# Window attention: the last three weighted sums of a step moved behind the next step's first two products of logits

**Trace summary.** One profiled execution on the slowest core, in us unless ns is written; L12 is line 12 of the kernel. 1 busy time (PEld: TensorE's weight loads), 2 busy tenths in 40 slices (PEclk: granted clock), 3 DMA queues, 4 the chain that ended last, 5 costly groups with the idle time before them and its releaser, 6 DMA issues. The chain is left out here.

```text
span 1375.7 us, 27785 instructions; the slowest of 8 cores (1370.7 to 1375.7 us)
## 1 busy us (share of the span) xinstructions
PE 1264.2 (92%) x10686; PEld 701.8 (51%) x10686; DVE 983.4 (71%) x1925; ACT 817.8 (59%) x1409; POOL 217.2 (16%) x267
## 2 busy tenths in 40 slices
PE   4499399999999999999887899999999999989999
PEld 2477267777777777777552133333333333323444
DVE  6388367777777777777546888989879798824673
ACT  3277176666666666666442066666666766677542
POOL 5222233232223232222035000000000000000000
PEclk9799699999999999999877599999999999999999
DMA  9547985756666665755035000000000000001000
GB/s 288 168 185 264 257 216 155 189 148 176 167 166 160 173 164 157 185 151 134 2 95 162 31 1 7 1 7 1 7 4 5 19 1 18 1 7 30 6 7 12
DMA packets 114694, 134.97 MB, mean 98 GB/s; under 512 B 24488, under 2 KB 112087, under 8 KB 113151
## 3 DMA queue, kind: packets, MB, share of 16 engines
q1 hardware_dynamic: 113554, 126.89, 33.9%
q10 hardware_dynamic: 1008, 6.31, 1.4%
HBM read 41.15 MB, written 24.49 MB: 48 GB/s over the span
## 5 line engine op out<-in xcount | busy, mean ns | idle before, releaser
L1656 DVE TENSOR_REDUCE maxima_of_parts<-max_ps 128x1 f32<-128x448 f32 x686 | 383.7, 617 | 52.1 <-PE max_ps L1514 45.1
L1712 ACT ACTIVATE weights<-s_ps 128x768 f32<-128x768 f32 (+1 forms) x400 | 308.7, 823 | 146.6 <-PE s_ps L1529 146.0
L995 DVE CUSTOM_DVE_ANT_1 minus_logits<-logits_ps,bias_table 128x784 f32<-128x784 f32 x196 | 189.9, 970 | 78.3 <-PE logits_ps L873 78.3
L1514 PE MATMUL max_ps<-k_stack,q_stack 96*128 96x448 bf16 (+1 forms) x728 | 237.0, 378 | 3.1 <-DVE maxima_of_parts L1656 3.0
L1100 ACT ACTIVATE probs<-minus_logits,minus_max 128x784 f32<-128x784 f32 x196 | 185.3, 945 | 86.1 <-DVE minus_max L995 86.1
L1529 PE MATMUL s_ps<-q_stack,k_stack 99*128 99x384 bf16 (+1 forms) x800 | 197.2, 333 | 6.8 <-ACT weights L1712 5.9
L1542 PE MATMUL sums_ps<-weights,values 128*32 128x384 f32 (+1 forms) x1600 | 175.3, 510 | 0.7 <-ACT weights L1712 0.3
L763 DVE COPY probs_turned<-turned_ps 128x512 f32<-128x512 f32 x196 | 135.2, 690 | 48.8 <-PE turned_ps L897 48.8
L897 PE MATMUL turned_ps<-identity_w,probs 128*128 128x128 f32 x1176 | 163.6, 275 | 1.3 <-ACT probs L1100 0.9
L1514 PEld LDWEIGHTS max_ps<-k_stack,q_stack 96*128 96x128 bf16 (+1 forms) x728 | 66.6, 97 | 170.0 <-DVE maxima_of_parts L1656 133.1
L897 PEld LDWEIGHTS turned_ps<-identity_w,probs 128*128 128x128 f32 x1176 | 133.7, 141 | 32.3 <-issue 23.7
(11 more groups left out here) (220 smaller groups left out, 1417.8 us busy)
## 6 DMA issues: line engine op xcount, KB each, us to landing
k_window_stack<-k_window_parts SPq DMA_DIRECT2D x294, 196.0 KB, 3.8
samp<-scratch_samples SPq DMA_DIRECT2D x46, 360.0 KB, 3.0
scratch_samples<-samples_sb SPq DMA_DIRECT2D x3, 3528.0 KB, 12.7
scratch_samples<-parts_then_samples SPq DMA_DIRECT2D x2, 3528.0 KB, 13.7
bias_table<-in_bias_table ACTq DMA_DIRECT2D x1, 5408.0 KB, 28.9
q_window_stack<-scratch_qw_parts SPq DMA_DIRECT2D x42, 112.0 KB, 3.6
k_stack<-w SPq DMA_DIRECT2D x42, 112.0 KB, 2.3
patch<-in_patches SPq DMA_DIRECT2D x3, 1152.0 KB
```

Source lines behind the costliest of these rows:

```text
L995: dve.tensor_tensor_reduce(out=logit[:, g].rearrange("p (h r c) -> p h r c", h=2, c=RS), in0=wide_bank("logits", n, g)[:, :, 0:HS].rearran ...
L1514: last = pe.matmul(bank[size * place_of:size * place_of + size, 0:ROWT], qs[u][0:KD, j, first:first + size], ks[u][0:KD, j, keys], start=T ...
L1656: dve.tensor_reduce(most[:, half, i, kc:kc + 1], bank[:, 0:ROWT], AX.X, ALU.max).then_inc(max_out, 1)
L1712: act.activation(prob[:, k % RING, :, 0:width], sps[s % 2][:, :, 0:width], ACT.Exp, scale=float(HC ** -0.5)).then_inc(weights_ok, 1)
```

**Timings so far.**

- three timed runs: 1379.53, 1429.83 and 1470.16 us, median 1429.83
- the profiled execution: 1377.52 us
- its span on the slowest core: 1375.7 us (all cores 1370.7 to 1375.7)
- TensorE matmuls busy: 1264.2 us, 92%
- VectorE busy: 983.4 us, 71%
- ScalarE busy: 817.8 us, 59%
- the stretch 320 to 400 us: TensorE, VectorE, ScalarE: 79.14, 60.22 and 54.51 of 80 us, granted clock 1.00

**Computes.**

```python
# per image: 49 windows of 64 queries, 8 heads of 16 channels, 784 sampled keys for each window
k = conv1x1(samp, Wk, bk); v = conv1x1(samp, Wv, bv)
attn = einsum('bwqc,bwcs->bwqs', wq * SCALE, k) + bias     # logits
attn = softmax(attn, axis=-1)                              # over the 784 samples
out = einsum('bwqs,bwcs->bwqc', attn, v)                   # weighted sums
x = x + conv1x1(out, Wp, bp)
```

**Change tried.** The sums of parts 4, 5 and 6 of a window leave the end of their step and run in the next step, after its first two products of logits and before the first turns. The buffers of copied parts go from three to five. On ScalarE the copy of four finished windows moves from the end of the step with `n % 4 == 0` to just after the first exponential of the following step. After the loop the last ones are done by themselves.

```diff
-        TURNED = 3
+        LATE = 4
+        TURNED = 5
...
                     logits(n, 0)
                     logits(n, 1)
+                    if n >= 2:
+                        for i in range(LATE, PARTS):
+                            weigh(n - 2, i)
                     if n:
                         turn(old, 0)
                         turn(old, 1)
...
                         weigh(old, 3)
                         turn(old, 5)
                         turn(old, 6)
-                        weigh(old, 4)
-                        weigh(old, 5)
-                        weigh(old, 6)
...
                     step(n)
+                for i in range(LATE, PARTS):
+                    weigh(NW - 2, i)
...
                     exps(n, 0)
+                    if n % END == 1 and n > 1:
+                        copy_weighted(n // END - 1)
...
                     exps(n, 3)
-                    if n % END == 0 and n:
-                        copy_weighted(n // END - 1)
...
                     step(n)
+                copy_weighted(len(groups) - 2)
```

**Estimate beforehand.** TensorE was taken to bound the windows' stage. From the profiled 1377.5 us, 47 steps x 0.43 us = 20 us came off (26 us with 0.55), giving 1357 us, range 1344 to 1371.

**Effect.** Change in run time: -1.5%.

Four runs of the changed kernel gave 1357.11 to 1360.08 us, median 1358.37. Its ratio to the kernel before is 0.9853, with a 95% interval of 0.9841 to 0.9866: 1.5% faster, and within the 2% bound. Some of the runs of before were disturbed on some cores (the four have a median of 1404.68 us); the ratio leaves those out, and the undisturbed ones (1378.89 and 1379.53 us) agree within 0.2% with the profiled execution of 1377.52 us that the forecast counted from.

What follows compares the result with a forecast made beforehand.

Steps and rivals of the forecast that it cites:

- the gain is the sums' wait and nothing else: Stage of the 49 windows: only the sums' waiting counted as gain, 47 steps x 0.43 us = 20 us.
- TensorE sets the pace of the windows: In a windows' step of about 9.86 us, TensorE's matmuls run nearly without a gap while VectorE and ScalarE idle.
- The last three sums wait for copies: At a step's end, the sums' loads take 1.02 us against 0.59 without waiting: 0.43 us lost, or 0.55 by idle time.
- Two products of logits take about 0.8 us and cover the last copy: At a step's end, logits from about 465.7 us fill TensorE's hole until the last copy ends at 466.47 us.
- Each change of kind on TensorE costs an issue gap: Slower case: gaps of 0.20 us before logits and 0.31 after, paid once more, cost 24 us; kernel about 1382 us.
- The five buffers put no copy behind the late sums: In the windows' steps, with five buffers of copied parts, no copy has to wait for the late sums; no size given.

**Why the prediction came close in its sum and failed in some of its steps.**

The forecast was 1357 us, from 20 us off an execution of 1377.5 us; four runs measured a median of 1358.37 us, 0.9853 of the time before. **The cause of 19 of the 22 us that the stage of the windows lost is one wait that went away.** At the end of each step (one window) TensorE turned the last parts of the probabilities, VectorE and ScalarE copied them, and the sums of these parts stood next in TensorE's own order. The sums' weight loads took 1.02 us where 0.59 us would do. After the change the next step's logits run while the copies do, and the loads take 0.59 us. That is 0.43 us a step, 47 times, 20 us. The proof that it was the copies: with the order left as it was and the copies of the last two parts cut from 0.69 and 0.60 us to 0.29 and 0.28 us (128 of their 512 columns), the kernel came to 0.9852 of the time before and the stage from 499 to 480 us; with the same cut made in the new order the step stayed at 9.40 us.

That the total came out near the forecast's 20 us is in part luck. The step that failed is that the gain is the sums' wait and nothing else: the stage lost 22 us, as TensorE also waited for VectorE in a place to which the sum gave nothing (last item). Against that, in the profile after, the slowest core began the stage late. Two variants of the changed kernel with the same stage (476.1 to 476.9 us), one with the short copies and one with three buffers, came to 0.9835 and 0.9839, which is nearer 22 us.

- *TensorE sets the pace of the windows, and VectorE and ScalarE sit idle in front of it.* Right but for one place, the last item here. The time taken out of TensorE's row of work came out of the step: the stretch from the first load after the last turns to the first load of the next turns went from 2.00 to 1.57 us, 0.43 us, and the four kinds of step (without an ending, the finishing of four windows, and with its first, second and third stage) lost 0.57, 0.47, 0.41 and 0.42 us. The matmul row did not show this room: before, matmuls counted as busy for 79.14 of 80 us, and still 0.47 of 10.3 us, the mean step, could go. The weight loads did (58.12 us in those 80 us, 61.77 after). The Trainium skill, in Perfetto Trace Analysis, Identifying the Most-Contended Engine, says to judge TensorE's headroom by the work done against the peak and by the loads' busy share, and not by the matmuls' busy share; the trace agrees, as the matmuls' share, 99%, left no room for the 4% that went.
- *The last three sums wait for copies, 0.43 us a step, perhaps 0.55.* The smaller figure was right for the stretch. The larger one is the idle time put down to the two copies; it leaves out that the same loads take 0.59 us when they run as one block and 3 x 0.16 = 0.48 us when they wait, so 0.11 us of the wait comes back as longer loads.
- *Two products of logits take about 0.8 us and cover the last copy.* Right: 0.78 us from the logits' load to the sums' load, and the copy ended 0.80 us after the logits' load began, before the last of the three sums needed it. It was more than was needed: in a run with the sums already behind the first product, no sum waited either.
- *Each change of kind on TensorE costs an issue gap (idle time of the load row in which the profile shows nothing waited for), 0.20 or 0.31 us, and paying both once more, with the moved copy holding up the keys, would eat the gain.* This was the forecast's way to a slower kernel, and its price was too high, by more than twice. The change had no more changes of kind than before. When one more was put in, by splitting the two products of logits around the sums, the gap of 0.31 us appeared and the stretch grew by 0.12 us, the whole stage by 5.6 us instead of 15. The matmul rows, whose ends are modelled, show no hole there (the first product from 459.95 to 460.47, the sums from 460.40). By this price, an estimate, two more would have taken 11 of the 20 us (2 x 0.12 x 47), and not 24. The moved copy, which no run took back alone, did not hold up the keys: in a step that has it, ScalarE's copy of the projected keys began at 461.69 us, 0.04 us after the projection ended (460.17 + 1.48), as in a step before the change (460.41 against 458.82 + 1.55).
- *The five buffers put no copy behind the late sums.* Right, but it stopped short: with three buffers the changed kernel took 0.9839 of the time before, the same within the intervals. The sums are late only past the next two products, still ahead of the turns whose copies need the buffers.
- *The gain is the wait of the sums and nothing else, since VectorE sits idle in front of TensorE.* This step failed: a term of the sum was put at nothing. The stage became 22 us shorter, 0.47 us a step over 47 steps, where the sum had 0.43. The other 0.04 us, about 2 us in all, is a wait of TensorE's key projection for VectorE. In a step without an ending, before the change, the projection's load began 0.13 us after the turns' loads had ended (458.79 against 457.80 + 0.86), and after it there is no such gap (450.66 against 449.83 + 0.86). VectorE's first pass over the logits, which frees the projection's bank in the code, ended just ahead of that load before (457.69 + 0.97 = 458.66) and well ahead of it after (449.17 + 0.96 = 450.13). The four kinds of step bear it out: the step without an ending lost 0.57 us and the one with an ending's first stage, where this gap fell from 0.07 to 0.02 us, 0.47; the two with the later stages, where it stayed at about 0.13 and 0.03 us, lost 0.41 and 0.42. That this part needs the new order is shown: with short copies in the old order the gap of 0.13 us is still there, and about 3 us of the stage with it (479.6 to 480.2 against 476.4 to 476.8 us), of which about 1 us is what is left of the copies' wait (1.59 us in the stretch, not 1.57). That VectorE's pass is what holds the load is read from the traces and the code; no run took it apart.

Why a wait for a copy stops work that is ready: the logits' operands were there (after the change the same load begins 0.17 us behind the turns' loads), but in the trace before their load began at 466.88 us, after the last sum's at 466.53 us. The Trainium skill states in PSUM — Partial Sum Buffer, Engine vs sequencer instructions, that matmuls start and complete in program order. The trace agrees.

**What to carry to other kernels.**

Where a fast engine hands a piece to a slower one and needs it back, look for the place where its own order puts the use right behind the hand-over, and move work that is ready into the hole. Here one product of logits was enough to end the wait, and two together cost less, since one split a block (5.6 us more in the stage). To size it, compare the same group of loads where it waits with where it doesn't (1.02 against 0.59 us here), and to prove it, shorten the awaited copy alone: if that gives nearly the same gain in the old order (19 of 22 us here) and none in the new, the wait was the cause. Before adding buffers for such a move, follow which use each copy now waits for: three did as well as five here.

**What the hardware showed that was not expected.**

A gap in the weight loads is not an idle TensorE. One more 0.31 us gap per step cost 0.12 us, and the logits' loads on its two sides took 0.28 us in place of 0.47 us. Inserting a block of another kind between two products of logits was therefore cheaper than the load row made it look.
